# A cross attention and RWKV kernel: scan by halves of the channels, norms read from PSUM, group norm deviations with tokens on partitions

## The edit

- **Out projection.** Its result has channels on partitions. GpSimd prepares the residual twice, plain and weighted. The transposes go. The sum of squares is taken by a product with a matrix of ones, and root and reciprocal are taken on 128 x 100 values.
- **Down product.** Two banks of 256 columns, three products each instead of three of 512. The residual is added in PSUM by a product with the identity.
- **Layer norms.** Statistics and scaling read PSUM by halves of the columns; the sum is copied to SBUF later. ScalarE's next table is loaded behind the shifted shares, or (second norm) behind the squares of the channel mix.
- **Scan.** A unit is now a pair of value indices for half of the channels. There are still 16 units of 400 columns. A spread is four products of 200 columns. Only the first halves of values, keys and decays precede the first unit; one mix, the second first-layer product and the other halves come between the spreads. All collections come behind the last spread.
- **Group norm.** The variances are 100 x 32 with tokens on partitions; VectorE and ScalarE widen two tiles each, and a product with the identity turns them. The gate bias of the last two channel tiles is added by VectorE, not by products.

```diff
+UNITS = RS // 2
...
-        x_tok, xb_att, xb_mlp = (place(C) for _ in range(3))
+        x_tok, xb_mlp = place(C), place(C)
+        x_bias, x_weighted, ones_sq = place(KT, T), place(KT, T), place(P)
...
-        y_rstd = place(T)
+        y_rstd, y_rstd_wide = place(KT, HP), place(KT, P)
...
-        Z = place(RS, KT, T)
+        Z = place(2 * RS, KT // 2, T)
...
+        def pair_of(n):
+            return Z[:, 2 * n:2 * n + 2]
+        def half_of(v, n):
+            h = n // UNITS * (KT // 2)
+            return v[:, h:h + KT // 2]
...
+        def twice(v):
+            return v.rearrange("p (o m) t -> p o (m t)", o=1).to_broadcast([P, 2, N // 2])
...
-        OUT_BANKS, UP_BANKS, DOWN_BANK = 0, 0, 4
+        OUT_BANKS, UP_BANKS, UP_RING, DOWN_BANKS = 0, (5, 7, 0, 1), 4, (4, 3)
...
-        LERP_ORDER, XF_ORDER = (VAL, W, KEY, REC, GATE), (VAL, W, KEY)
-        PROJ_BANK = {VAL: 1, KEY: 2, REC: 0, GATE: 4}
...
+        LERP_ORDER, XF_ORDER = (W, VAL, KEY, REC, GATE), (W, VAL, KEY)
+        PROJ_BANK = {VAL: (2, 3), KEY: (4, 3), REC: (0, 0), GATE: (1, 1)}
         VB_BANKS = [5, 6, 2]
...
+        BY_VECTOR = [2 * UNITS - 1]
+        BY_POOL = [n for n in range(2 * UNITS) if n not in BY_VECTOR]
...
-                for half in range(2):
-                    mm = pe.matmul(PS[0:T, OUT_BANKS + half, 0:HC], attn[:, k, :], out_w[:, k, half * HC:(half + 1) * HC],
+                for m in range(KT):
+                    mm = pe.matmul(PS[:, OUT_BANKS + m, 0:T], out_w[:, k, m * P:(m + 1) * P], attn[:, k, :],
...
+            def mlp_residual(half):
+                pe.matmul(PS[0:T, DOWN_BANKS[half], 0:HC], ident[0:T, 0:T], xb_mlp[0:T, half * HC:(half + 1) * HC],
+                          start=True, stop=False)
+            pe.wait_ge(xb_done, 1)
+            mlp_residual(0)
             def down_step(k):
                 pe.wait_ge(hid_lo, k + 1)
                 pe.wait_ge(down_lo, k + 1)
-                mm = split_product(PS[0:T, DOWN_BANK, :], [x[:, k, :] for x in hid2], down2[k % RING], k == 0, k == MT - 1)
-                mm.then_inc(down_step_done, 1)
+                for half, b in enumerate(DOWN_BANKS):
+                    mm = split_product(PS[0:T, b, 0:HC], [x[:, k, :] for x in hid2],
+                                       [w[:, half * HC:(half + 1) * HC] for w in down2[k % RING]], False, k == MT - 1)
+                    if k == MT - 1:
+                        mm.then_inc(down_full, 1)
+                if k < MT - 1:
+                    mm.then_inc(down_step_done, 1)
             for j in range(MT):
                 if j % UP_TILES == 0:
                     pe.wait_ge(up_in[j // UP_TILES], 16)
-                if j >= 4:
-                    pe.wait_ge(up_scaled, j - 3)
+                if j >= UP_RING:
+                    pe.wait_ge(up_scaled, j - UP_RING + 1)
                 for k in range(KT):
                     if j == 0:
                         pe.wait_ge(rn_dve, k + 1)
-                    mm = pe.matmul(PS[:, UP_BANKS + j % 4, 0:T], up_w[:, j // UP_TILES, k, (j % UP_TILES) * P:(j % UP_TILES + 1) * P], normed[:, k, :],
+                    mm = pe.matmul(PS[:, UP_BANKS[j % UP_RING], 0:T], up_w[:, j // UP_TILES, k, (j % UP_TILES) * P:(j % UP_TILES + 1) * P], normed[:, k, :],
                                    start=(k == 0), stop=(k == KT - 1))
                 mm.then_inc(up_full, 1)
                 if j == 1:
-                    pe.wait_ge(rms_spread, 1)
-                    pe.transpose(PS[:, RES_BANKS[0], 0:T], rms_wide[0:T, :], ident[0:T, 0:T]).then_inc(rms_turned, 1)
-                if j >= 3:
-                    down_step(j - 3)
+                    pe.wait_ge(start_set, 6)
+                    for k in range(KT):
+                        pe.wait_ge(sq_done, k + 1)
+                        mm = pe.matmul(PS[:, RMS_BANK, 0:T], ones_sq, res_sq[:, k, :], start=(k == 0), stop=(k == KT - 1))
+                    mm.then_inc(rms_full, 1)
+                    mlp_residual(1)
+                if j >= 4:
+                    down_step(j - 4)
...
+            def spread(n):
+                h, t = n // UNITS, 2 * (n % UNITS)
+                if n == 0:
+                    pe.wait_ge(pick_done, VQ)
+                    pe.wait_ge(v_lo, 1)
+                if n == 1:
+                    pe.wait_ge(dec_exp, KT)
+                if n == 2:
+                    pe.wait_ge(v_kept, 1)
+                if n == UNITS:
+                    pe.wait_ge(v_lo, 2)
+                if n >= len(VB_BANKS):
+                    pe.wait_ge(a_done, n - len(VB_BANKS) + 1)
+                for i in range(2):
+                    for part in (1, 0):
+                        mm = pe.matmul(PS[:, VB_BANKS[n % len(VB_BANKS)], i * (N // 2):(i + 1) * (N // 2)], pick[:, t + i, :],
+                                       flat(v2[part][:, 2 * h:2 * h + 2, :]), start=(part == 1), stop=(part == 0))
+                mm.then_inc(vb_full, 1)
+            def collect(n):
+                h = n // UNITS
+                if n == 0:
+                    pe.wait_ge(k_kept, 2)
+                    pe.wait_ge(ku_done, KT)
+                if n in BY_VECTOR:
+                    pe.wait_ge(p_dve, BY_VECTOR.index(n) + 1)
+                else:
+                    pe.wait_ge(p_pool, BY_POOL.index(n) + 1)
+                for t in (2 * (n % UNITS), 2 * (n % UNITS) + 1):
+                    j, i = t % VQ, t // VQ
+                    pe.matmul(PS[j * DH:(j + 1) * DH, Y_BANK, h * (N // 2):(h + 1) * (N // 2)], gather[:, i, :],
+                              flat(Z[:, h * RS + t, :, :]), start=(i == 0), stop=(i == RS // VQ - 1)).then_inc(y_full, 1)
+            def project_residual():
+                pe.wait_ge(x1_done, 2)
+                pe.wait_ge(g_done, 1)
+                pe.wait_ge(bonus_done, 1)
+                for half, b in enumerate(WO_BANKS):
+                    pe.matmul(PS[0:T, b, 0:HC], ident[0:T, 0:T], x1[0:T, half * HC:(half + 1) * HC], start=True, stop=False)
+            def project_gate_bias(k, half):
+                pe.wait_ge(l1_in["Wo"], 16)
+                pe.wait_ge(gw_done, 2 * k + 2)
+                pe.matmul(PS[0:T, WO_BANKS[half], 0:HC], gate_b[:, k, :], l1_w["Wo"][:, k, half * HC:(half + 1) * HC],
+                          start=False, stop=False)
             mix_first(0)
-            mix_first(1)
-            for f in LERP_ORDER[:4]:
+            keep_warm(2, 1, ident)
+            for f in LERP_ORDER[:3]:
                 mix_product(f)
-            pe.wait_ge(mix_tanh, 2)
-            project(VAL, "Wv")
-            pe.wait_ge(l1_in["dec_w1"], 16)
+            pe.wait_ge(l1_in["dec_w"], 32)
             pe.wait_ge(xf_done, XF_ORDER.index(W) + 1)
             for k in range(KT):
                 mm = pe.matmul(PS[0:DEC, DEC1_BANK, 0:T], dec_w1[:, k, :], xf[W][:, k, :], start=(k == 0), stop=(k == KT - 1))
...
-            project(KEY, "Wk", (0, 1))
-            pe.wait_ge(l1_in["dec_w2"], 16)
+            project(VAL, "Wv", (0, 1), v_tiles)
             pe.wait_ge(dec_tanh, 1)
             for m in range(KT):
                 mm = pe.matmul(PS[:, DEC2_BANK, m * T:(m + 1) * T], dec_w2[:, m * P:(m + 1) * P], dec_t, start=True, stop=True)
             mm.then_inc(dec2_full, 1)
...
+            project(KEY, "Wk", (0, 1), k_tiles)
             spread(0)
             spread(1)
-            project(REC, "Wr", (0, 1))
+            mix_first(1)
             spread(2)
-            project(REC, "Wr", (2,))
+            mix_product(REC)
             spread(3)
-            project(REC, "Wr", (3,))
+            project(VAL, "Wv", (2,), v_tiles)
             spread(4)
-            mix_product(GATE)
+            project(VAL, "Wv", (3,), v_tiles)
+            project(REC, "Wr", (0,), r_tiles)
             spread(5)
+            project(REC, "Wr", (1,), r_tiles)
             spread(6)
             spread(7)
+            pe.wait_ge(v_kept, 2)
+            project(KEY, "Wk", (2, 3), k_tiles)
             spread(8)
-            collect(0)
+            pe.wait_ge(lerp_done, LERP_ORDER.index(REC) + 1)
+            mix_product(GATE)
             spread(9)
-            collect(1)
+            pe.wait_ge(rk_done, 1)
+            project(REC, "Wr", (2,), r_tiles)
+            project(REC, "Wr", (3,), r_tiles)
             spread(10)
...
+            project(GATE, "Wg", (0,), g_tiles)
+            spread(11)
+            project(GATE, "Wg", (1,), g_tiles)
+            spread(12)
+            project(GATE, "Wg", (2,), g_tiles)
+            spread(13)
+            project(GATE, "Wg", (3,), g_tiles)
+            spread(14)
+            pe.wait_ge(rk_done, 2)
             pe.matmul(PS[:, RK_BANK, 0:N], const("rk_sum"), flat(rk), start=True, stop=True).then_inc(rk_full, 1)
             spread(15)
...
+            for n in range(13):
+                collect(n)
+            project_residual()
+            collect(13)
+            project_gate_bias(0, 0)
+            collect(14)
+            collect(15)
```

(194 more changed lines are left out.)

277 lines of the change are left out of this document (112 added, 165 removed).

## The program it belongs to

```python
attn_out = attn_out @ out_w + out_b + residual
out = rmsnorm(attn_out, postnorm_w)
x = gelu(out @ mlp_w1 + mlp_b1) @ mlp_w2 + mlp_b2 + residual
...
xa = _ln(x, ln1_w, ln1_b)
sx = jnp.concatenate([state[:, i0 + 1][:, None], xa[:, :-1]], axis=1) - xa
t = jnp.tanh((xa + sx * maa_x) @ maa_w1).reshape(B, L, 5, -1)
mw, mk, mv, mr, mg = einsum('blfd,fdc->blfc', t, maa_w2)      # one factor per mix
xw = xa + sx * (maa_w + mw)                                   # and so for k, v, r, g
w = jnp.exp(-jnp.exp(time_decay + jnp.tanh(xw @ decay_w1) @ decay_w2))
r, k, v, g = xr @ Wr.T, xk @ Wk.T, xv @ Wv.T, silu(xg @ Wg.T)
def step(s, inp):
    k_l, v_l, w_l, r_l = inp
    a = k_l[..., :, None] * v_l[..., None, :]
    out = jnp.einsum('bhs,bhst->bht', r_l, faaaa * a + s)
    return (a + w_l[..., None] * s, out)
_, outs = jax.lax.scan(step, s0, seq)
y = ((y - gm) * jax.lax.rsqrt(gv + EPS)).reshape(B, L, C) * gn_w + gn_b
x = x + y * g @ Wo.T
xc = _ln(x, ln2_w, ln2_b)                                     # then the channel mix
x = x + sigmoid(xr2 @ fWr.T) * (square(relu(xk2 @ fWk.T)) @ fWv.T)
```

## Baseline

| What | Value |
|---|---|
| Median time (range of 2 runs) | 152.54 us (152.24 to 152.84) |
| The profiled execution: its own time, and its span | 152.75 us, 150.5 us |
| TensorE busy (PE) | 142.9 us, 95% |
| VectorE (DVE), ScalarE (ACT), GpSimd (POOL) busy | 100.6, 76.5, 31.7 us |
| Granted TensorE clock, mean | 1.000 on both dies |
| 55 to 75 us (up and down products): PE, DVE, ACT | 20.0, 13.6, 16.1 us of 20 |
| 104 to 111 us (scan): PE, DVE, POOL | 6.1, 7.0, 6.0 us of 7 |
| 116 to 125 us (scan): PE, DVE, POOL | 9.0, 8.3, 6.9 us of 9 |

### Its profile

How to read it: one execution, slowest core, us unless ns; L and a number is a source line. 1 busy time by engine, 2 the same in 40 slices (tenths; PEclk the granted TensorE clock), 3 DMA queues, 4 the chain that set the end, 5 groups by cost and what they waited for, 6 DMA issues and landing times.

```text
span 150.5 us, 2777 instructions; the slowest of 8 cores (149.0 to 150.5 us)
## 1 busy us (share of the span) xinstructions
PE 142.9 (95%) x1055; PEld 117.2 (78%) x1055; DVE 100.6 (67%) x248; ACT 76.5 (51%) x194; POOL 31.7 (21%) x53
## 2 busy tenths in 40 slices
PE   7999999999989999999998999999899999999992
PEld 7489887777767788889867799999468356888881
DVE  4278686786893376776666663658999993457813
ACT  3132843774783589877675791272201942019510
POOL 1000000000091000000002006901998779000000
PEclk9999999999999999999999999999999999999999
DMA  5999999999998289999999600000000000000001
GB/s 111 202 295 325 336 340 327 320 345 259 302 366 309 109 250 302 299 316 329 322 318 361 281 2 0 4 2 0 0 4 0 0 0 0 0 4 0 0 0 54
DMA packets 4884, 25.57 MB, mean 170 GB/s; under 512 B 659, under 2 KB 987, under 8 KB 2440
## 3 DMA queue, kind: packets, MB, share of 16 engines
q1 hardware_dynamic: 4870, 25.40, 52.8%
q10 hardware_dynamic: 2, 0.00, 0.0%
HBM read 25.20 MB, written 0.20 MB: 169 GB/s over the span
## 4 chain that ended last, share of the span: by engine, by line
PE 82%; DVE 7%; ACT 4%; POOL 4%; issue 2%; DVEq 0%; ACTq 0%; POOLq 0%
PE PS L612 10%; PE PS L555 9%; PE PS L389 7%; PE PS L368 6%; PE PS L370 6%; PE PS L369 6%; PE PS L375 4%; POOL arena L1286 3%; PE PS L460 3%; PE PS L663 3%; PE PS L752 3%; PE PS L672 3%; PE PS L497 3%; PE PS L595 3%; PE PS L649 3%; PE PS L427 2%
## 5 line engine op out<-in xcount | busy, mean ns | idle before, releaser
L555 PEld LDWEIGHTS PS<-arena 128*128 128x128 f32 x128 | 16.3, 191 | 1.7 <-issue 0.4
L1286 POOL TENSOR_TENSOR arena<-arena 128x400 f32<-128x400 f32 x15 | 15.3, 1038 | 10.1 <-ACT arena L933 7.3
L555 PE MATMUL PS<-arena 128*128 128x100 f32 x128 | 16.2, 273 | 0.2 <-DVE arena L1072 0.2
L612 PE MATMUL PS<-arena 128*128 128x100 f32 x128 | 15.9, 275 | 0.3 <-POOL arena L1273 0.3
L612 PEld LDWEIGHTS PS<-arena 128*128 128x128 f32 x128 | 15.5, 191 | 0.7 <-issue 0.6
L1167 DVE TENSOR_TENSOR_SCAN arena<-PS,arena 128x400 f32<-128x400 f32 x16 | 15.6, 979 | 0.0
L375 PEld LDWEIGHTS PS<-arena 128*128 128x128 f32 x92 | 13.0, 212 | 2.9 <-issue 1.6
L375 PE MATMUL PS<-arena 128*128 128x128 f32 x92 | 13.7, 298 | 1.0 <-POOL arena L1238 1.0
L803 ACT ACTIVATE arena<-arena 100x461 f32<-100x461 f32 x16 | 10.7, 674 | 3.8 <-DVE arena L1017 3.8
L1085 DVE TENSOR_TENSOR down_w_lo<-arena,down_w_hi 128x512 fp32r<-128x512 f32 x16 | 11.0, 687 | 0.5 <-ACT down_w_hi L858 0.4
L1246 POOL TENSOR_TENSOR arena<-arena 100x512 f32<-100x512 f32 x2 | 2.5, 1289 | 40.2 <-DMA arena<-in_mlp_b 40.2
(11 more groups left out here) (192 smaller groups left out, 311.5 us busy)
## 6 DMA issues: line engine op xcount, KB each, us to landing
arena<-in_up_w SPq DMA_DIRECT2D x4, 1024.0 KB, 21.5
arena<-in_down_w SPq DMA_DIRECT2D x4, 1024.0 KB, 20.8
arena<-in_hk SPq DMA_DIRECT2D x4, 488.0 KB, 8.2
arena<-in_mix_w SPq DMA_DIRECT2D x1, 1280.0 KB, 9.1
arena<-in_v_w SPq DMA_DIRECT2D x1, 1024.0 KB, 12.1
arena<-in_q_w SPq DMA_DIRECT2D x2, 512.0 KB, 13.7
arena<-in_out_w SPq DMA_DIRECT2D x1, 1024.0 KB, 13.4
arena<-in_Wv SPq DMA_DIRECT2D x1, 1024.0 KB, 12.0
```

Source lines behind the costliest of these rows:

```text
L555: mm = pe.matmul(PS[:, UP_BANKS + j % 4, 0:T], up_w[:, j // UP_TILES, k, (j % UP_TILES) * P:(j % UP_TILES + 1) * P], normed[:, k, :], star ...
L612: mm = pe.matmul(PS[:, PROJ_BANK[f], m * T:(m + 1) * T], l1_w[name][:, k, m * P:(m + 1) * P], xf[f][:, k, :], start=(k == 0), stop=(k == K ...
L1286: pool.tensor_tensor(Z[:, t, :, :], Z[:, t, :, :], r32, ALU.mult).then_inc(p_pool, 1)
```

## Expected

The prediction took a chain through two layer norms and the VectorE-filled scan between them to set the end. Norms 2.5 + 2.5, MLP -0.5, scan 3.5, group norm 0.7: about 8.7 us from 152.5, so 144.0 us, range 141.0 to 149.0.

## Timing with the edit

Change in run time: -3.1%.

| | Before | After |
|---|---|---|
| Median time, all executions | 152.89 us | 148.11 us |
| Median time of those that are compared | 152.73 us | 148.02 us |
| Ratio, with its 95% interval | | 0.9688 (0.9665 to 0.9711) |
| The profiled execution: its time, its span | 152.75, 150.5 us | 147.75, 146.0 us |
| TensorE busy | 142.9 us | 138.8 us |

Against the kernel before on the same chip the change saves 3.1%, about 4.8 us. The time lies in the range of the prediction, but the gain is little more than half of the 8.5 us forecast.

A forecast was written before the change was run, and what follows sets the result against it.

The forecast's parts named there:

- the earlier start of the scan: Ahead of the scan: half the values and keys, one mix and a first-layer product move behind its start, about 5 us earlier.
- The loss inside the scan: In the scan loop: VectorE takes about 1.5 us more, for the receptance mix and the second split of the values.
- net gain of the scan: Scan: the earlier start less VectorE's added work in the loop, 3.5 us net.
- The failed step: Both layer norms: residual adds and 1.28 us table loads leave the chain, statistics overlap the down product; 2.5 us gained in each.
- adds and overlap: Layer norms: the part of their forecast gain not from table loads, 2.4 us (5.0 us less two loads of 1.28).
- The cost in the MLP: Up and down stage: about 1.5 us more TensorE work, less 1 us from dropping the turns after the out projection.
- The group norm: Group norm after the scan: reciprocal over a quarter of the columns and fewer bias products, 0.5 to 1 us gained.
- The strongest way to slower: Scan spreads: narrow fp32r products at plain fp32 price, 1.5 us a spread, kernel about 158 us; slower by over 2%: 0.19.

## Review

### Why the prediction was right in direction and range, and too large in size

**The main cause of the 4.8 us is the earlier start of the scan, and this was forecast.** The change puts half the values, half the keys, one mix and a first-layer product behind the first unit, which was said to start the scan about 5 us earlier. VectorE's first outer product moved from 99.05 to 93.45 us. Of these 5.6 us, 4.45 lie between the first mix product and the scan, where half the values (half of 3.57 us), half the keys (1.79 us) and one mix (0.9 us) left TensorE's queue. With 3.5 us of the deferred products put back ahead of the first spread (and TensorE's idle time filled) the kernel took 151.7 us in a single execution, and the median span grew by 4.3 us: most of the gain hangs on this order. With only the first-layer product and the mix put back, 2.3 us at the start became 2.2 us at the end.

**The loss inside the scan had the right size, but not for the reason given.** The forecast was 1.5 us more of VectorE's work, from the receptance mix and the second split of the values. The stretch grew by 1.4 us. VectorE's work in it grew by 1.1 us (the sum of durations, which overlap a little) and its waits from 0.44 to 0.92 us. The forecast had no such wait: a spread behind the first gate tile, which waits for GpSimd's gate mix. With that mix one unit earlier the wait was gone and the scan 1.0 us shorter. The forecast net gain of the scan was 3.5 us; measured were 4.45 - 1.4 = 3.05 us.

**The failed step is that the norms would give 2.5 us each.** Measured are 1.2 us at most for the first and 0.45 us for the second. The prediction took the 1.28 us of a table load in the chain of waits as what its removal gives. But reciprocal, scaling and turns ran beside the load. At the second norm of the kernel before, the first share began 136.68 - 135.25 = 1.43 us behind the end of the root; after, without the load, 132.05 - 130.81 = 1.24 us. The load was 0.19 us longer than its neighbour, and even that was lost again behind VectorE's copies of the sum: from the statistics to the channel mix it is 2.94 us before and 2.98 us after. With both loads put back the kernel took 147.7 us, against 148.0 without. In the first norm the Tanh load only moved, to a place where 0.99 us of it is in the chain.

The adds that went were 0.7 us and twice 0.4 us in the chain, and part of that was paid back. VectorE scales two halves from PSUM in 1.00 us where one instruction over 512 columns of SBUF had taken 0.55 us. The later copies delay the shifted products. And the residual goes through TensorE, which costs 0.5 us ahead of the output projection of time mixing. With both norms reading SBUF again (and the residual products gone) the norms took 1.4 us more, but the kernel only 0.7 us, where the forecast had put 2.4 us on adds and overlap (5.0 us less two loads of 1.28). By the Trainium skill, VectorE: DVE Perf Modes, sections "Why PSUM operands drop a tier" and "Mode 2×_2P — use both read ports for one tensor", an fp32 operand from PSUM holds VectorE to one element a cycle, where a scaling by one scalar per partition reaches two from SBUF. The trace agrees: 0.56 us for 256 columns from PSUM, 0.55 us for 512 from SBUF.

By the Trainium skill, ScalarE: Activation LUTs, section "What ACT_TABLE_LOAD costs", a switch is about 1283 ns of load and some 1380 ns of drain. The trace agrees with the load (1283 ns) and not with the rest: the load from 83.46 us was followed by ScalarE's next instruction at 84.76 us.

A part of the 1.2 us at the first norm is not the norm's. In the kernel before, the tanh behind the first-layer product ended at 85.94 us and the first mix product followed 0.55 us later, behind the second first-layer product; after, with that product moved behind the start of the scan, it followed 0.14 us later. So up to 0.4 us of it belong to the earlier start of the scan.

**The cost in the MLP was sized about right.** Forecast were 1.5 us more of TensorE work in the up and down stage, less 1 us of transposes ahead of it. From the first up product to the end of the last down product it took 27.5 us instead of 26.25 (medians of the cores), 1.2 us more: 0.9 us for the sum of squares and 0.4 us for a residual product. Three products of 256 columns take 0.12 us each, just half of the 0.23 us for 512, so halving them was all but free. Ahead of the stage 1.2 us were won, 1.0 us of it between the last out product and the first up product. The last down product ended at 78.90 us instead of 78.85: no gain and no loss, against 0.5 us of loss in the forecast.

**The group norm gained nothing.** 0.5 to 1 us was forecast for a reciprocal over a quarter of the columns; 32 of 100 is a third. It fell from 0.78 to 0.35 us. But widening takes 0.36 us behind it, and the stretch up to the out projection is 0.25 us longer. A term of it was left out of the forecast: the residual of the second norm, added by TensorE ahead of the group norm (1.04 us in the chain). In the run with both norms on SBUF, which leaves these products out, the stretch is 6.1 us, against 6.6 us in the changed kernel and 6.3 us before. So they cost 0.5 us, and the rest of the change around the group norm gave 0.2 us.

**The strongest way to slower did not happen.** It was that fp32r products of 200 columns would run at the price of plain fp32, about 1.5 us a spread, and the kernel at 158 us. A spread of four took 0.46 us, about 0.11 us a product, and TensorE kept up.

Set side by side, forecast and measured: norms 5.0 and about 1.65 us, scan 3.5 and 3.05, MLP -0.5 and -0.05, group norm 0.7 and -0.25. The norms' share is taken between the last down product and the first mix (1.2 us, medians of the cores) and between the out projection and the channel mix (0.45 us). That the time still lay in the range is owed to the width of the range, 8 us.

### What to carry to other kernels

Work that must only be done before the middle of a long pass of one engine belongs behind the start of that pass: put it between the feeding instructions, as long as the feeder stays ahead (one such tile here waited for a third engine, and cost 0.92 us). A long item in the chain is worth only what it exceeds the work beside it; before counting a table load or an add, write down the second longest path between the same two points. When an operand moves from SBUF to PSUM, compare the durations of each instruction that reads it, and count what the sum costs on the engine that now makes it.

### What the runs showed of the hardware that was not expected

- **An idle TensorE came back at half its clock.** With the deferred products ahead of the scan it stood for 3.2 us, from 99.8 to 103.0 us. On the slowest core its granted clock was 0.64 from 102 to 104 us, then 0.50 up to 108 us, and 0.65 up to 110. A receptance tile of eight products took 2.00 us instead of 1.05 us, and the kernel 153.5 us instead of 151.7 us (one execution) with the gap filled; by the median spans it is 151.1 against 149.5 us. By the Trainium skill, TensorE: Matmul & The Clock Gate, section "What's actually happening", the engine's clock is gated to half after it has been idle. The trace agrees: 0.50 is 1.2 GHz.
- **Narrow fp32r products are cheap.** Starts lay 0.11 us apart at 200 columns, 0.12 us at 256 and 0.23 us at 512, while two plain fp32 products of 200 columns took 0.77 us in the group norm of the kernel before.
